# One subtraction moved up GpSimd's queue, and eight spare products on TensorE, in a recurrent layer with experts

## The chip, the cores and the metric

One core of a Trainium2 chip runs the whole program. The metric is device time in microseconds (us), the median of the runs of one kernel. The core's engines work beside each other, each through its own list of instructions in order: TensorE multiplies matrices, VectorE and ScalarE work on elements, GpSimd works on elements and issues indirect DMAs (gathers, scatters), SyncE issues the other DMAs. An engine waits for another by a semaphore.

## The reference

The input is 2 sequences of 2048 tokens with 128 channels. After a layer norm two branches see the same tokens, and the output is `x + s * silu(m)`.

```python
# branch s: recurrent mixing, 16 heads of 8 x 8 state, then a feed-forward block
xx = shift(h) - h                      # h: normed rows; the token before, minus this one
r, k, v, g, w = projections of h + xx * mu_*
decay = exp(-exp(w0 + tanh(xw @ wA) @ wB))
S = decay * S + k v^T                  # over 2048 tokens
o = r . (S + u * k v^T)                # then group norm, gate g, Wo, residual
x = x + gelu(rms(x) @ ffn_w1) @ ffn_w2
# branch m: 16 experts, each takes its 512 best tokens by a sigmoid score
xin = h[topk_ids]; eo = silu(xin @ gw + gb) * (xin @ up_w + up_b)
out.at[topk_ids].add((eo @ down_w + down_b) * score); out += shared expert
```

## The kernel before

The 4096 tokens are 8 segments of 512. The state is held as 8 rows of 128 partitions x 512 tokens (`kvS`, inside the tile that the profile calls `state`). For segment c and row i, a key x value product (`kv`, L461 on GpSimd, L614 on VectorE) fills the row, a scan over the tokens (`scan`, L589, VectorE) turns it into the state, and `r_state` (L598) multiplies it by r.

The program has an opening and a loop. The opening norms and transposes the tokens, finds each expert's 512 tokens by a search, runs the shared expert, and starts segments 0 and 1. It ends when the list of tokens `idx` is ready: GpSimd then gathers expert 0's rows (`gather`, L473, four indirect DMAs per expert), TensorE finishes the last biases (`bias_sum`, L1354 and L1356), and SyncE stores the sums. VectorE waits for these stores to land before it enters the loop.

The loop has stages p = 1 to 7, of 8 steps each; n counts the steps and each is a quarter of an expert. The order in each engine is written out by hand. In stage p, VectorE scans segment p, finishes segment p-1, and mixes the inputs of segment p+2 (`mixes`, L581). TensorE interleaves the expert's products (`expert_step`, L1431 and L1432; `expert_down`, L1443), the projections (L1247), and the turning of gathered rows (`turn_x`, L1422). ScalarE does the activations, among them the silu of each expert step (L1099), and it loads a table when the function changes.

At the head of stage 1 each engine runs:

- VectorE: scan row 0, add up the outputs of segment 0 (`sum_o`, L626), then alternately `r_state` of one row and the scan of the next up to row 3, then the first mix for segment 3, and then `hid_step` 0 and 1 (L784), which make the first half of the hidden layer of expert 0. Pieces of the norm of segment 0 follow (`normalise`, L644).
- TensorE: turn expert 0's rows, center segment 0's outputs (`center_o`, L1265), project v of segment 2, two expert steps, the variance (`var`, L1281), and then expert step 2, which waits for `hid_step` 0.
- GpSimd: gather expert 0, products 3 and 4 of segment 1, gather expert 1, products 5, 6 and 7, wait for the stores, the difference `xx` for segment 3 (`diff`, L453), gather experts 2 and 3.

`diff(c)` waits for `mix_ready` to reach 5c, that is for the last mix of the segment before, and the mixes of segment c wait for it. `xx` is one tile, shared by all segments. The products read `k_sb` and `vb`, the difference reads `hT`; all are in the on-chip memory.

Of the kernel before, what the change touches and what calls it, by code (L numbers as in the profile page):

```python
# [32 lines left out]
NSEG = TOK // SEG  # L33
# [37 lines left out]
def build(nc, d, out):  # L71
    ctx = ExitStack()
    with ctx:
        def sb(name, shape, dt=F32):
            return ctx.enter_context(nc.sbuf_tensor(name, shape, dt))

        def ps(name, shape, dt=F32):
            return ctx.enter_context(nc.psum_tensor(name, shape, dt))

        def sem(name):  # L80
            return ctx.enter_context(nc.semaphore(name))
# [7 lines left out]
        ident = sb("ident", [P, P])  # L89
# [24 lines left out]
        xnT = sb("xnT", [P, NSEG, SEG])  # L114
# [83 lines left out]
        pR = [ps(f"pR{i}", [P, SEG]) for i in range(2)]  # L198
# [36 lines left out]
        def after(engine, sem, n):  # L235

            if n > 0:
                engine.wait_ge(sem, n)
# [37 lines left out]
        dec_made = sem("dec_made")  # L276
# [23 lines left out]
        slotT_used = sem("slotT_used")  # L300
# [44 lines left out]
        def shared_hid(n, f):  # L345

            if n < EARLY:
                return gl[:, 2 * (n % 2) + f, :]
            return xnT[:, n, :] if f else gl[:, n - EARLY, :]
# [13 lines left out]
        with nc.Block() as block:  # L363
# [83 lines left out]
            def _(pool):  # L447
                G = nc.gpsimd

                def diff(c):  # L450

                    after(pool, mix_ready, 5 * c)
                    G.tensor_tensor(xx, hT[:, c, 0:SEG], hT[:, c, 1:SEG + 1], ALU.subtract).then_inc(xx_ready, 1)  # L453

                def kv(c, i):

                    after(pool, carried, 1 if c == 0 else DK * (c - 1) + i + 2)
                    if i == 0:
                        after(pool, v_spread, 16 * c + 16)
                        after(pool, taken["K"], c + 1)  # L460
                    G.tensor_tensor(kvS[:, i, 1:SEG + 1], vb[:, VPOS[i], :], k_sb, ALU.mult).then_inc(kv_ready, 1)  # L461

                def rms_pow(c):

                    after(pool, mse_ready, c + 1)
                    G.tensor_tensor(ms[:, 2, :], ms[:, 1, :], minus_half[:, 0:NB], ALU.pow).then_inc(mpow_ready, 1)

                def gather(e, *blocks):

                    if e >= EP:  # L470
                        after(pool, y_ready, e - EP + 1)
                    for q in blocks:
                        G.indirect_dma_start(xg[e % EP][:, q, :], None, rows[:, :],  # L473
                                             bass.IndirectOffsetOnAxis(ap=idx[:, e * NB + q:e * NB + q + 1], axis=0)
                                             ).then_inc(gathered[e % EP], 16)

                def scatter(e, *blocks):

                    if e < E - 1:
                        after(pool, y_ready, e + 1)  # L480
                    after(pool, dram_written, e * 16 * NB)
                    for q in blocks:
                        if e == E - 1:
                            pool.wait_ge(last_ready, q + 1)
                        G.indirect_dma_start(moe_sum[:, :],  # L485
                                             bass.IndirectOffsetOnAxis(ap=idx[:, e * NB + q:e * NB + q + 1], axis=0),
                                             y[:, e % 2, q, :], None, compute_op=ALU.add).then_inc(dram_written, 16)
# [56 lines left out]
                pool.wait_ge(table_written, TABLE)  # L544
                gather(0, 0, 1, 2, 3)
                kv(1, 3)
                kv(1, 4)
                gather(1, 0, 1, 2, 3)
                kv(1, 5)
# [4 lines left out]

                for p in range(1, NSEG):
                    c, e0 = p + 1, 2 * (p - 1)
                    if p + 2 < NSEG:
                        diff(p + 2)
                    gather(e0 + 2, 0, 1, 2, 3)
                    if p >= 2:  # L560
                        scatter(e0 - 1, 0, 1, 2, 3)
                    gather(e0 + 3, 0, 1, 2, 3)
                    rms_pow(p - 1)
                    scatter(e0, 0, 1)
                    scatter(e0, 2, 3)
# [671 lines left out]
            def _(pe):  # L1237
                X = nc.tensor
# [102 lines left out]
                def bias_sum(c):  # L1341

                    pe.wait_ge(selscore_ready, 1)
                    bank = pG[1] if c == NSEG - 1 else pY
                    if bank is pY:
                        pe.wait_ge(pY_taken, EARLY + c)
                    if c < EARLY:
                        X.matmul(bank[:, :], ident[:, :], xnT[:, c, :], start=True, stop=False)
                    else:
                        pe.wait_ge(shared_hid_ready, 2 * c + 2)  # L1350
                    for b in range(NB):
                        if c >= EARLY:
                            for f in range(2):
                                X.matmul(bank[:, b * P:(b + 1) * P], shared_hid(c, f)[:, b * P:(b + 1) * P],  # L1354
                                         sh_dn[:, f, :], start=(f == 0), stop=False)
                        ins = X.matmul(bank[:, b * P:(b + 1) * P], selscore[:, b * P:(b + 1) * P], down_b[:, c, :],  # L1356
                                       start=False, stop=(c >= EARLY or b == NB - 1))
                    ins.then_inc(pY_made, 1)
# [46 lines left out]
                def spread_list():  # L1405
# [8 lines left out]
                                           start=True, stop=True, tile_position=(0, 32 * c))  # L1414
                    ins.then_inc(idx_made, 1)

                def turn_x(e):

                    after(pe, gathered[e % EP], (e // EP + 1) * 16 * NB)
                    after(pe, y_ready, e - 1)  # L1420
                    for b in range(NB):
                        ins = X.transpose(pY[:, b * P:(b + 1) * P], xg[e % EP][:, b, 0:D], ident[:, :])  # L1422
                    ins.then_inc(xT_made, 1)
# [137 lines left out]
                bias_sum(NSEG - 2)  # L1561
                pe.wait_ge(idx_ready, 1)
                bias_sum(NSEG - 1)
                pe.wait_ge(pY_taken, EARLY + NSEG)
                pe.wait_ge(slotT_used, 1)
                turn_x(0)

                for p in range(1, NSEG):
                    c, fin, going = p + 1, p - 1, p + 1 < NSEG
                    for i in range(DK):  # L1570
                        n = DK * (p - 1) + i
# [5 lines left out]
                        if f == 2:  # L1577
                            turn_x(e + 1)
# [33 lines left out]
                for i in range(DK):  # L1612
                    n = DK * last + i
                    e, f = n // NF, n % NF
                    expert_step(e, f)
                    if i == 0:
                        ff1(last - 1, 1)
                        center_o(last)
                    if f == 0:
                        expert_down(e - 1)  # L1620
                    if i == 1:
                        ff2(last - 1)
                        var(last, (taken["F"], last * NF))
                    if i == 2:
                        turn_x(e + 1)
                    if i == 3:
                        w_out(last, (taken["VAR"], last + 1))
                    if i == 5:
                        turn_h2(last, (taken["FO"], last))
# [66 lines left out]
```

## Time and profile before

| | us |
|---|---|
| median of 3 runs | 526.23 (526.21 to 526.49) |
| the profiled execution | 527.0 |
| span of its profile | 525.2 |
| TensorE busy in the span | 439.3 |
| VectorE busy | 389.2 |
| GpSimd busy | 281.5 |
| ScalarE busy | 274.4 |

The mean granted TensorE clock of the profiled execution is 0.943 of full speed (2.4 GHz). The span runs from the first to the last instruction; the execution's own time lies 1.8 us above it. One matrix product of 4-byte numbers appears as two records. In the rows, `second`, `tmp` and `state` are memory regions that hold several things one after the other.

### The profile page before, as it was taken

How to read it: one execution, taken by the hardware profiler on the slowest of the kernel's cores; microseconds unless marked ns; L12 is line 12 of the kernel's file. 1: busy time of each engine (PE TensorE's matmuls, PEld its weight loads, DVE VectorE, ACT ScalarE, POOL GpSimd, SP SyncE). 2: the span in 40 equal slices, each digit the busy share in tenths (PEclk: the TensorE clock that was granted, in tenths of full speed). 3: DMA queues.
4: the chain of work that ended last, by engine and by line, in shares of the span. 5: the costliest groups of instructions: out<-in, count | busy, mean ns of one | idle time of the engine just before them, and what ended most of it. 6: DMA issues, size and time to landing. Idle time of an engine off the chain costs nothing.

```text
span 525.2 us, 6252 instructions
## 1 busy us (share of the span) xinstructions
PE 439.3 (84%) x2068; PEld 254.8 (49%) x2068; DVE 389.2 (74%) x750; ACT 274.4 (52%) x452; POOL 281.5 (54%) x205
## 2 busy tenths in 40 slices
PE   0847677776685699999999999999999999999850
PEld 0524244342485254565375375455556556656630
DVE  7675487587983969879969978987986985834317
ACT  3568584473111526564753845756486385356333
POOL 3972194146107836385655837638556576624540
PEclk9979879799899789999999999999999999999985
DMA  8301947000125573294357439329438533333249
GB/s 222 96 0 36 237 109 160 1 1 0 41 67 168 140 178 42 81 200 114 74 134 190 72 91 223 50 74 198 116 72 182 147 79 58 91 66 57 33 72 269
DMA packets 46784, 55.70 MB, mean 106 GB/s; under 512 B 4832, under 2 KB 39072, under 8 KB 45728
## 3 DMA queue, kind: packets, MB, share of 16 engines
q1 hardware_dynamic: 35488, 46.38, 33.7%
q0 software_dynamic: 11264, 8.92, 11.4%
q8 instruction: 17, 0.28, 0.2%
q14 instruction: 15, 0.12, 0.1%
HBM read 42.44 MB, written 12.85 MB: 105 GB/s over the span
## 4 chain that ended last, share of the span: by engine, by line
PE 56%; DVE 25%; ACT 8%; issue 5%; DMA 3%; POOL 1%; POOLq 0%; DVEq 0%; SPq 0%; ACTq 0%
PE pY L1443 8%; PE pG L1431 7%; PE pU L1432 6%; PE pR L1247 5%; DVE state L589 5%; PE pR L1315 5%; PE pR L1307 4%; DVE rs L598 3%; ACT tmp L1117 3%; PE pO L1273 3%; DVE mix L581 2%; PE pG L1326 2%; PE pU L1327 2%; PE pY L1478 2%; DVE state L614 2%
## 5 line engine op out<-in xcount | busy, mean ns | idle before, releaser
L485 POOL DMA_INDIRECT moe_sum<-y,idx x64 | 115.3, 1802 | 96.6 <-DVE y L791 80.0
L589 DVE TENSOR_TENSOR_SCAN state<-dec,state 128x512 f32<-128x512 f32 x64 | 94.1, 1470 | 9.9 <-issue 8.7
L1099 ACT ACTIVATE second<-pG,ex_bias 128x512 f32<-128x512 f32 x64 | 44.1, 690 | 69.7 <-PE pU L1432 69.5
L784 DVE SCALAR_TENSOR_TENSOR second<-pU,ex_bias,second 128x512 f32<-128x512 f32 x64 | 47.3, 740 | 35.0 <-PE pY L1443 25.2
L1431 PE MATMUL pG<-second 128*128 128x512 f32 x128 | 69.4, 625 | 4.2 <-DVE second L784 4.1
L1432 PE MATMUL pU<-second 128*128 128x512 f32 x128 | 66.3, 599 | 0.0
L1443 PEld LDWEIGHTS pY<-second 128*128 128x128 f32 x496 | 57.5, 192 | 12.6 <-issue 7.4
L1443 PE MATMUL pY<-second 128*128 128x128 f32 x496 | 58.5, 276 | 3.2 <-issue 1.6
L473 POOL DMA_INDIRECT second<-row_table,idx x32 | 36.3, 1136 | 32.5 <-DVE idx L775 23.4
L598 DVE TENSOR_TENSOR rs<-r,state 128x512 f32<-128x512 f32 x64 | 45.3, 707 | 5.5 <-PE pO L1273 4.9
L473 POOL DMA_INDIRECT tmp<-row_table,idx x32 | 37.4, 1170 | 9.3 <-issue 9.0
L1432 PEld LDWEIGHTS pU<-second 128*128 128x128 f32 x128 | 24.8, 193 | 31.7 <-issue 31.7
L1431 PEld LDWEIGHTS pG<-second 128*128 128x128 f32 x128 | 21.5, 194 | 33.3 <-issue 27.9
L1247 PE MATMUL pR<-mix,w_rkvg 128*128 128x512 f32 x64 | 36.2, 665 | 0.0
L497 POOL TENSOR_TENSOR gl<-second 128x512 f32<-128x512 f32 x12 | 16.3, 1359 | 36.3 <-ACT second L1082 31.8
L1315 PEld LDWEIGHTS pR<-w_f,gl 128*128 128x128 f32 x256 | 29.8, 192 | 4.9 <-issue 3.3
L614 DVE TENSOR_TENSOR state<-state,k_sb 128x512 f32<-128x512 f32 x48 | 31.0, 688 | 0.1
L581 DVE SCALAR_TENSOR_TENSOR mix<-xx,vec,hT 128x512 f32<-128x512 f32 x40 | 30.4, 780 | 0.4
L1315 PE MATMUL pR<-w_f,gl 128*128 128x128 f32 x256 | 30.0, 275 | 0.7 <-ACT gl L1075 0.7
L1307 PE MATMUL pR<-h2T,w_f 128*128 128x512 f32 x64 | 30.1, 593 | 0.0
L1075 ACT ACTIVATE gl<-pR 128x512 f32<-128x512 f32 x32 | 18.4, 596 | 22.1 <-PE pR L1307 22.0
L1117 ACT ACTIVATE tmp<-tmp,thr 128x512 f16<-128x512 f32 x30 | 21.3, 716 | 11.2 <-DVE thr L687 11.2
(196 smaller groups left out, 788.6 us busy)
## 6 DMA issues: line engine op xcount, KB each, us to landing
state<-v_dram SPq DMA_DIRECT2D x8, 2048.0 KB, 12.8
second<-in_ex_gu SPq DMA_DIRECT2D x16, 512.0 KB, 3.8
second<-in_ex_dn SPq DMA_DIRECT2D x16, 256.0 KB, 2.6
row_table<-xa SPq DMA_DIRECT2D x8, 288.0 KB, 9.2
state<-in_x SPq DMA_DIRECT2D x4, 512.0 KB, 5.8
v_dram<-v_sb SPq DMA_DIRECT2D x8, 256.0 KB
moe_sum<-y SPq DMA_DIRECT2D x8, 256.0 KB, 2.3
xa<-in_x SPq DMA_DIRECT2D x8, 256.0 KB, 13.8
```

Source lines behind the costliest of these rows:

```text
L473: G.indirect_dma_start(xg[e % EP][:, q, :], None, rows[:, :], bass.IndirectOffsetOnAxis(ap=idx[:, e * NB + q:e * NB + q + 1], axis=0)).the ...
L485: G.indirect_dma_start(moe_sum[:, :], bass.IndirectOffsetOnAxis(ap=idx[:, e * NB + q:e * NB + q + 1], axis=0), y[:, e % 2, q, :], None, co ...
L589: V.tensor_tensor_scan(kvS[:, i, 1:SEG + 1], dec[c % 2], kvS[:, i, 1:SEG + 1], kvS[:, i, 0:1], ALU.mult, ALU.add).then_inc(scan_done, 1)
L598: V.tensor_tensor(rs[:, i % NRS, :], r_sb[c % 2], kvS[:, i, 0:SEG], ALU.mult).then_inc(rs_ready, 1)
L784: V.scalar_tensor_tensor(hid[:, f, :], pU[f % 2][:, :], ex_bias[:, 1, e * NF + f:e * NF + f + 1], sg[:, f % 2, :], ALU.add, ALU.mult).then ...
L1099: A.activation(sg[:, f % 2, :], pG[f % 2][:, :], ACT.Silu, bias=ex_bias[:, 0, e * NF + f:e * NF + f + 1]).then_inc(sg_ready, 1)
L1247: X.matmul(o[0:LORA, :] if name == "A" else o[:, :], w, mix[:, m, :], start=True, stop=True).then_inc(made[name], 1)
L1307: X.matmul(pR[F_BANK[f]][:, :], w_f1[:, f * P:(f + 1) * P], h2T[:, :], start=True, stop=True).then_inc(made["F"], 1)
L1315: ins = X.matmul(pR[BANK["FO"]][:, b * P:(b + 1) * P], gl[:, f, b * P:(b + 1) * P], w_f2[:, f, :], start=(f == 0), stop=(f == NF - 1))
L1431: X.matmul(pG[f % 2][:, :], wx[:, e % 2, 0, f * P:(f + 1) * P], rhs, start=True, stop=True)
L1432: X.matmul(pU[f % 2][:, :], wx[:, e % 2, 1, f * P:(f + 1) * P], rhs, start=True, stop=True).then_inc(gu_made, 1)
L1443: ins = X.matmul(half[:, b * P:(b + 1) * P], hid[:, f, b * P:(b + 1) * P], wx[:, e % 2, 2, f * P:(f + 1) * P], start=(f == 0), stop=(f == ...
```

## The change

GpSimd issues the difference for segment 3 (`diff(3)`) between products 3 and 4 of segment 1, and no longer at the head of stage 1. The differences for segments 4 to 7 stay at the heads of stages 2 to 5.

TensorE gets eight products of the identity by the first normed tokens, 128x128 by 128x512, into a bank of its accumulator (`pR[0]`) that nobody reads until the next projection overwrites it. They stand behind the last `bias_sum` and ahead of `turn_x(0)`. The wait for `slotT_used` stands ahead of them, the wait for `pY_taken` behind them; `dec_made` is waited for once more.

```diff
                 gather(0, 0, 1, 2, 3)
                 kv(1, 3)
+                diff(3)
                 kv(1, 4)
                 gather(1, 0, 1, 2, 3)
...
                 for p in range(1, NSEG):
                     c, e0 = p + 1, 2 * (p - 1)
-                    if p + 2 < NSEG:
+                    if 1 < p < NSEG - 2:
                         diff(p + 2)
                     gather(e0 + 2, 0, 1, 2, 3)
...
+                def keep_busy(n):
+
+                    pe.wait_ge(dec_made, 3)
+                    for _ in range(n):
+                        X.matmul(pR[0][:, :], ident[:, :], xnT[:, 0, :], start=True, stop=True)
+
...
                 pe.wait_ge(idx_ready, 1)
                 bias_sum(NSEG - 1)
+                pe.wait_ge(slotT_used, 1)
+                keep_busy(8)
                 pe.wait_ge(pY_taken, EARLY + NSEG)
-                pe.wait_ge(slotT_used, 1)
                 turn_x(0)
```

## Rows read from the trace of the kernel before

**Rows 1.** The page's head and its clock row (40 equal slices, tenths)

```profile
span 525.2 us, 6252 instructions
...
PEclk9979879799899789999999999999999999999985
```

**Rows 2.** The chain of waits, 150 to 215 us (start us, us, what)

```profile
164.57 3.28 issue
...
172.53 5.74 DVE state L589
...
181.96 0.67 DVE second L784
...
182.68 2.08 PE pG L1431 x2
184.75 1.71 PE pU L1432 x2
...
207.28 0.86 PE pG L1431 x2
```

**Rows 3.** Stretches: us, busy time of each engine, granted clock, DMA share, GB/s

```profile
140.80:144.20 3.40, 2.92 (x34) 2.40 (x35) 3.40 (x3) 0.00 (x0) 0.00 (x0) 0.50 0.00 0
164.00:168.00 4.00, 0.85 (x7) 0.45 (x5) 0.15 (x1) 1.20 (x2) 3.83 (x4) 1.00 0.73 212
168.10:174.90 6.80, 5.12 (x6) 2.19 (x7) 6.70 (x8) 1.09 (x2) 5.88 (x5) 0.50 0.64 210
175.00:181.70 6.70, 3.59 (x9) 1.32 (x7) 6.56 (x7) 4.57 (x5) 5.93 (x5) 1.00 0.51 106
181.80:188.50 6.70, 5.82 (x10) 2.93 (x11) 3.64 (x6) 3.16 (x4) 5.18 (x6) 0.50 1.03 220
188.60:230.00 41.40, 41.40 (x190) 23.73 (x189) 34.62 (x58) 22.63 (x33) 20.96 (x14) 1.00 0.43 101
```

**Rows 4.** Timeline of VectorE, 167 to 173 us (start, us, what)

```profile
167.85 1.29 DVE L589 TENSOR_TENSOR_SCAN state<-dec,state 128x512 f32<-128x512 f32 x1 [8.70 <-issue]
...
172.53 5.73 DVE L589 TENSOR_TENSOR_SCAN state<-dec,state 128x512 f32<-128x512 f32 x1
```

**Rows 5.** Timeline of GpSimd, 70 to 178 us

```profile
70.17 10.13 POOL L461 TENSOR_TENSOR state<-state,k_sb 128x512 f32<-128x512 f32 x6
...
164.46 2.50 POOL L461 TENSOR_TENSOR state<-state,k_sb 128x512 f32<-128x512 f32 x2
...
171.45 1.00 POOL L473 DMA_INDIRECT second<-row_table,idx  x1 [0.30 <-issue]
172.47 3.70 POOL L461 TENSOR_TENSOR state<-state,k_sb 128x512 f32<-128x512 f32 x3
176.14 1.03 POOL L453 TENSOR_TENSOR xx<-hT 128x512 f32<-128x512 f32 x1
```

**Rows 6.** Timeline of VectorE in the opening, around 72 us

```profile
72.09 2.10 DVE L589 TENSOR_TENSOR_SCAN state<-dec,state 128x512 f32<-128x512 f32 x1
```

**Rows 7.** Timeline of TensorE, 163 to 179 us

```profile
163.84 0.39 PE L1356 MATMUL pG<-second,selscore 128*128 128x128 f32 x2
166.12 0.63 PE L1422 MATMUL pY<-ident,second 128*128 128x128 f32 x4 [1.90 <-DMA second<-row_table,idx]
169.78 2.08 PE L1265 MATMUL pO<-cv,center 128*128 128x512 f32 x2 [3.02 <-DVE cv L626]
...
177.57 1.02 PE L1281 MATMUL pR<-og,headmean 128*128 128x512 f32 x2
```

**Rows 8.** Timeline of ScalarE, 181 to 183 us

```profile
181.77 0.63 ACT L1029 ACTIVATE og<-og 128x512 f32<-128x512 f32 x1
```

**Rows 9.** Line L473, 167 to 172.5 us (gather of expert 1): landing

```profile
DMA to landing us min/median/max: 3.1/4.0/5.2
```

**Rows 10.** TensorE's waits, 183 to 509 us (total us, times, longest)

```profile
PE pG L1431 <- DVE second L784: 4.1, 1, 4.1
PE pO L1273 <- DVE rs L598: 1.9, 3, 1.1
```

## The prediction

> **What bounds the kernel now.** I read the page first: the clock row [rows 1] shows slices under 9 up to the fifteenth (some 197 us) and none from there to the tail, so TensorE loses clock in the opening and at the head of the loop. Then the chain of waits around the change [rows 2]: it comes from the landing of the last store (the "issue" of 3.28 us up to 167.85), runs through VectorE with one piece of 5.74 us, a scan, ends there with `hid_step` 0 at 181.96 + 0.67 = 182.63, and passes to TensorE at 182.68. From there it is TensorE's: in 188.6 to 230.0 it is busy 41.40 of 41.40 us at full clock [rows 3]. From 183 to 509 us its longest single wait, after the 4.1 us that end at 182.68, is 1.1 us [rows 10]. So a microsecond won at 182.68 should reach the end, and one won on TensorE before 178 is worth nothing by itself. The first question is why VectorE gets to `hid_step` 0 only at 181.96, the second what clock TensorE has after it.
>
> VectorE's timeline answers the first [rows 4]. A scan takes 1.29 us at 167.85 and 5.73 us at 172.53. The longer one asks 0.06 us after GpSimd began products 5, 6 and 7 (172.47, 3.70 us), which the difference follows without a pause (176.14, 1.03 us) [rows 5]. GpSimd's run ends at 177.17, the scan at 178.26, so 1.09 us later, nearly a whole scan. The scan stood still while GpSimd ran four instructions.
>
> The stretches answer the second [rows 3]: the granted clock is 0.50 (1.2 GHz) in 168.1 to 174.9 and again in 181.8 to 188.5, each time after TensorE idled. It turned rows at 166.12 between two idle times and started again at 169.78, and it idled from 178.59 to 182.68 [rows 2, 7].
>
> **The change part by part.** *The difference leaves GpSimd's run.* At its new place it stands between products 3 and 4, which now run 164.46 to 166.96 [rows 5] with VectorE idle until 167.85. I take its 1.03 us there, so product 4 ends at 167.98, 0.13 us into VectorE's first scan. A scan that waits so ends 1.09 us behind GpSimd, as read above: 169.07 against 169.14 now, no loss. What the difference waits for (the mixes of segment 2) was finished before the list of tokens, so the new place adds no wait.
>
> Behind it, product 4, the gather of expert 1, products 5 to 7, the gathers of experts 2 and 3 and SyncE's spreading of v (which waits for product 7) are queued. The gather starts 1.0 us later, and its issues wait for some of VectorE's operations, so I put products 5 to 7 at 173.5 to 174.5. Gather 1's rows land at most 5.2 us after issue [rows 9]; issued by 174.5 they are there by 179.7, and TensorE turns them after expert step 2, after 182. What the gathers of experts 2 and 3 lose (1 to 2 us) is covered, as these rows are turned four expert steps and more behind expert 1's.
>
> VectorE now meets a run of three instead of four. A scan that asks just after its start costs 3.70 - 0.06 + 1.09 = 4.73 us instead of 5.73. The run may meet `r_state` instead of the scan; the time lost is then about the same, since the three run back to back either way. Bounds: if the first scan also loses to an issue of gather 1 (1.0 us, [rows 5]), nothing is won; if VectorE takes turns with the products, more is. I take 1.0 us, and `hid_step` 0 ends at 181.6.
>
> At this place a rule speaks for taking turns. In the opening a scan at 72.09 took 2.10 us [rows 6] inside a run of six products [rows 5]: it waited for one, and the six were stretched to 10.13 us. The Trainium skill, "SBUF — State Buffer", section "SBUF: two separate sides", says that VectorE and GpSimd hold their shared pair of ports for a whole instruction while the other blocks, and whichever starts first gets it. By one product of waiting (3.70 / 3 = 1.23) the scan of rows 4 would have taken 1.23 - 0.06 + 1.09 = 2.3 us, and it took 5.73; so I go by the row. By the rule, scan, `r_state` and mix would wait for one product each, `hid_step` 0 would end some 0.4 us sooner than I say, and the time be 523.6; I give that 0.1 of the forecast's chance.
>
> *The spare products.* The trace has no such idle-filling product, but the same shape: 0.86 us at full clock, 1.71 at half [rows 2]. They start when `bias_sum` is issued, about 164.06 [rows 7], and the clock is 1.00 there [rows 3]. Eight are 6.9 us, to 170.9, instead of idling. `turn_x(0)` moves from 166.12 to 170.9 and costs 0.44. Then center, v and two expert steps, six products, are 5.2 us at full clock, and the variance 0.9: TensorE is through at 177.4, against 178.59 now. So the spare products cost nothing while the clock holds: the five microseconds by which the rows turn later come back in the stretch that ran at 0.50. ScalarE gets its silu inputs and the variance about 1.1 us earlier, so the group norm's factor (ends 182.40, [rows 8]) comes at about 181.3. `normalise` follows the two `hid_step` and would need it at 182.2; without this part it would be the next thing late. The bounds: at half clock throughout the eight cost 13.7 us, at full clock 6.9.
>
> *The clock after the restart.* TensorE idles from 177.4 to 181.65, as long as now, so I expect the level to fall again. Now it fell at 181.8, 0.9 us ahead of the restart, and came back at 188.5 after 5.8 busy us [rows 3]. The first low stretch also began with TensorE idle, and lasted as long (6.8 us, 5.1 busy). The third, 140.8 to 144.2, is half as long, and TensorE was at work in it from near its start (2.92 of 3.40 us). With the restart at 181.65, just where the level fell, I take the short form: 3.4 us at half clock lose 1.7 us, where 5.9 now lose 2.95. That is 1.25 us more. Bounds: the level comes back where it does now (then half of the 1.0 us is lost too), or it doesn't fall at all (2.95 us won).
>
> A rule bears on this. The Trainium skill, "TensorE: Matmul & The Clock Gate", section "What's actually happening", says that the point at which the clock returns is not tied to the kernel's start and differs between runs of one kernel. By it either form can come in any run, and the mean gain would be smaller. The three times of before, within 0.28 us, show no such spread.
>
> *Sum*: 1.0 + 1.25 = 2.25 us. The profiled execution's 527.0 (span 525.2) becomes 524.75. The median lies 0.77 under that execution: 526.23 - 2.25 = 524.0.
>
> **The rivals.** *No measurable change.* The clock comes back at 188.5 whatever happens before; the 1.0 us is then worth 0.5, since its work is done at half clock: 525.7. Or the first scan loses to the gather: 526.2. For it: both low stretches that began in an idle time were the long form. Against: in the new order TensorE starts earlier in it.
>
> *A larger gain.* The level doesn't fall, or VectorE gets away between products 5 and 6 and TensorE restarts before it falls: 1.0 + 2.95 = 3.95 us, 522.3. For it: the opening's scan [rows 6]. Against: an idle time of 4.1 us was enough now, and the new one is hardly shorter.
>
> *Slower.* The spare products meet a low clock. TensorE must be through the variance when `hid_step` 0 ends: 181.65 against 177.4, so 4.2 us of room. Beyond 6.9 + 4.2 = 11.1 us for the eight, each microsecond moves expert step 2. At half clock they take 13.7 us, to 177.8; turning 0.9 and seven products at 1.71 follow, and step 2 starts at 190.6 instead of 182.68, from then on at full clock (2.95 back): 4.9 us slower, 531.1. For it: TensorE lost its clock at 168.1 and at 140.8 in the trace. Against: at 164 it is at 1.00 and the products leave no idle time. A smaller form is a queue behind gather 1 moved into the spreading of v.
>
> **How the numbers follow.** About 0.2%, 1.05 us, is what a measurement of this kernel tells from no change. Forecast 0.44, its own range 523.3 to 525.1; no measurable change 0.28; larger gain 0.14; slower 0.14. Faster is 0.44 + 0.14 = 0.58, within 0.28, slower 0.14. The range from 522.0 to 526.8 holds the forecast, no change and about half of the larger gain.
>
> **What would show it.** In the profile after: the difference at about 165.7; the longest scan of stage 1 about 1 us shorter than 5.73, with no GpSimd run of four beside it; clock 1.00 through 168 to 175; center at about 171.4; variance done near 177.4; expert step 2 at 181.6, and a low stretch behind it of some 3.4 us. I am wrong if the restart doesn't move (then another wait of VectorE holds it), if the low stretch keeps its 6.8 us, or if TensorE, at 188.6 to 230 without a pause now, has new gaps that give the gain back.

## The result and the profile after

The changed kernel takes 525.0 us (median of 20 runs, 521.31 to 526.45) against 526.38 (20 runs, 521.93 to 528.06); the ratio is 0.9963, 95% interval 0.9945 to 0.9981, so 1.0 to 2.9 us less. The profiled execution took 526.19 us with a span of 524.4, against 527.0 and 525.2. The forecast was 524.0, 2.25 less than the median it was made against. The times of one kernel come in two groups some 4 us apart: 6 of the 20 runs of the changed kernel lie between 521.3 and 522.0 and the others between 524.0 and 526.5, and 2 of the 20 of the kernel before lie near 522 and the others between 525.1 and 528.1.

VectorE's timeline of the changed kernel, 167 to 183 us (start, us, what), the answer to [rows 4]:

```profile
167.83 1.29 DVE L590 TENSOR_TENSOR_SCAN state<-dec,state 128x512 f32<-128x512 f32 x1 [8.74 <-issue]
...
172.50 1.28 DVE L590 TENSOR_TENSOR_SCAN state<-dec,state 128x512 f32<-128x512 f32 x1
...
174.61 4.73 DVE L590 TENSOR_TENSOR_SCAN state<-dec,state 128x512 f32<-128x512 f32 x1
...
180.85 1.41 DVE L785 SCALAR_TENSOR_TENSOR second<-pU,ex_bias,second 128x512 f32<-128x512 f32 x2
```

GpSimd's timeline beside it, the answer to [rows 5]:

```profile
165.62 1.04 POOL L453 TENSOR_TENSOR xx<-hT 128x512 f32<-128x512 f32 x1
166.62 1.26 POOL L461 TENSOR_TENSOR state<-state,k_sb 128x512 f32<-128x512 f32 x1
...
174.54 3.71 POOL L461 TENSOR_TENSOR state<-state,k_sb 128x512 f32<-128x512 f32 x3
```

The difference now runs while VectorE is idle. One scan still stands beside a run of GpSimd, now the scan of row 3, and it takes 4.73 us: it asks 0.07 us after the run's start and ends 1.09 us after its end. `hid_step` 0 starts at 180.85, where it started at 181.88.

TensorE's timeline, the answer to [rows 7], and the stretches that answer [rows 3]:

```profile
163.99 7.03 PE L1422 MATMUL pR<-xnT,ident 128*128 128x512 f32 x16
170.86 0.60 PE L1429 MATMUL pY<-ident,second 128*128 128x128 f32 x4
171.30 1.02 PE L1266 MATMUL pO<-cv,center 128*128 128x512 f32 x2
...
176.45 1.02 PE L1282 MATMUL pR<-og,headmean 128*128 128x512 f32 x2
181.65 2.07 PE L1438 MATMUL pG<-second 128*128 128x512 f32 x2 [4.18 <-DVE second L785]
```

```profile
168.10:174.90 6.80, 6.80 (x20) 3.21 (x19) 6.63 (x11) 1.68 (x3) 5.88 (x5) 1.00 0.56 197
...
180.40:187.10 6.70, 5.45 (x10) 2.76 (x11) 4.02 (x6) 3.44 (x5) 5.36 (x5) 0.50 1.05 237
188.60:230.00 41.40, 41.40 (x190) 23.73 (x189) 35.37 (x59) 23.20 (x33) 22.07 (x15) 1.00 0.45 104
```

The spare products end at 170.86, the clock stays at 1.00 through 168 to 175, the variance ends at 177.47, and TensorE restarts at 181.65. Then comes a low stretch of the long form, some 6.8 us and not 3.4. From 188.6 on TensorE is busy throughout, as before [rows 3], and apart from the one at the restart (4.2 us now) its waits in 182 to 509 us are the same as before: no new wait takes the gain back. The last products of the program show it, before and then after:

```profile
503.48 3.84 PE L1315 MATMUL pR<-w_f,gl 128*128 128x128 f32 x32 [0.69 <-ACT gl L1075]
```

```profile
502.28 3.84 PE L1316 MATMUL pR<-w_f,gl 128*128 128x128 f32 x32 [0.69 <-ACT gl L1076]
```

They start 1.20 us earlier. The span is only 0.8 us shorter, as what follows their start took 22.1 us in this execution and 21.7 in the one before.

A point that is comparable between kernels is the weighting by r of segment 2 (`weigh_own`, which writes `ruk`): it needs TensorE's projection and ScalarE's copy behind the restart. Counted from the start of the list of tokens it sums up the head of stage 1 and leaves the opening out.

| kernel | median us (runs) | profiled us | list of tokens | `hid_step` 0 | weighting by r | list to weighting |
|---|---|---|---|---|---|---|
| before | 526.38 (20) | 527.0 | 158.74 | 181.88 | 190.47 | 31.73 |
| after | 525.0 (20) | 526.19 | 158.67 | 180.85 | 189.27 | 30.60 |
| after_again | 524.85 (12) | 525.12 | 158.52 | 180.69 | 188.07 | 29.55 |
| diff_only | 524.02 (12) | 524.81 | 158.59 | 180.79 | 188.15 | 29.56 |
| products_only | 526.09 (12) | 527.28 | 158.79 | 182.06 | 190.59 | 31.80 |
| sixteen | 529.21 (12) | 529.99 | 159.57 | 183.45 | 192.57 | 33.00 |
| interleave | 524.16 (12) | 524.59 | 158.88 | 180.78 | 188.16 | 29.28 |
| run_ahead | 524.69 (12) | 524.77 | 158.23 | 180.49 | 187.81 | 29.58 |
| dve_kv8 | 521.91 (7) | 521.69 | 158.44 | 176.83 | 184.55 | 26.11 |
| dve_kv0 | 521.77 (12) | 521.79 | 157.88 | 176.26 | 184.86 | 26.98 |
| dve_kv6 | 520.82 (6) | 520.88 | 158.69 | 177.08 | 184.46 | 25.77 |
| early2 | 520.66 (8) | 517.28 | 154.78 | 171.04 | 180.16 | 25.38 |
| early5 | 519.35 (6) | 520.6 | 159.46 | 174.28 | 183.40 | 23.94 |

The times from list to weighting are of one execution each. From the weighting to the end of the span all thirteen profiles take 334.6 to 335.6 us, so what the head wins reaches the end to within 1 us.

The kernel before, run again beside the others on their chips, had medians of 526.11 (35 runs), 526.52 (26) and 526.23 (17); the ratios below are against these.

### The profile page after: what moved, and what is told of

Its sections match the earlier page's. It is cut to its first block, busy times and chain, and to the rows that moved or that the text cites. A ratio compares the mean times of both kernels' runs of the same rounds, so it can differ in the third digit from the quotient of the medians.

```text
span 524.4 us, 6285 instructions
## 1 busy us (share of the span) xinstructions
PE 442.9 (84%) x2084; PEld 257.0 (49%) x2084; DVE 389.4 (74%) x750; ACT 274.3 (52%) x452; POOL 281.9 (54%) x205
## 4 chain that ended last, share of the span: by engine, by line
PE 56%; DVE 25%; ACT 8%; issue 5%; DMA 3%; POOL 1%; POOLq 0%; DVEq 0%; SPq 0%; ACTq 0%
PE pY L1450 8%; PE pG L1438 7%; PE pU L1439 6%; PE pR L1248 5%; DVE state L590 5%; PE pR L1316 5%; PE pR L1308 4%; DVE rs L599 3%; ACT tmp L1118 3%; PE pO L1274 3%; DVE mix L582 2%; PE pG L1327 2%; PE pU L1328 2%; DVE state L615 2%; PE pY L1485 2%
## 5 line engine op out<-in xcount | busy, mean ns | idle before, releaser
L590 DVE TENSOR_TENSOR_SCAN state<-dec,state 128x512 f32<-128x512 f32 x64 | 93.0, 1454 | 9.9 <-issue 8.7
L473 POOL DMA_INDIRECT second<-row_table,idx x32 | 37.5, 1172 | 33.6 <-DVE idx L776 24.6
L473 POOL DMA_INDIRECT tmp<-row_table,idx x32 | 36.6, 1143 | 9.3 <-issue 8.7
L1248 PE MATMUL pR<-mix,w_rkvg 128*128 128x512 f32 x64 | 35.1, 647 | 0.0
L1076 ACT ACTIVATE gl<-pR 128x512 f32<-128x512 f32 x32 | 18.3, 596 | 22.1 <-PE pR L1308 22.1
L1118 ACT ACTIVATE tmp<-tmp,thr 128x512 f16<-128x512 f32 x30 | 21.3, 715 | 12.1 <-DVE thr L688 12.1
```

Of the source, the lines that this page charges most:

```text
L590: V.tensor_tensor_scan(kvS[:, i, 1:SEG + 1], dec[c % 2], kvS[:, i, 1:SEG + 1], kvS[:, i, 0:1], ALU.mult, ALU.add).then_inc(scan_done, 1)
L1248: X.matmul(o[0:LORA, :] if name == "A" else o[:, :], w, mix[:, m, :], start=True, stop=True).then_inc(made[name], 1)
```

## The experiments

### Which of the two parts pays

**diff_only**, the changed kernel without the spare products:

```diff
                 pe.wait_ge(slotT_used, 1)
-                keep_busy(8)
```

> The difference for segment 3 at its new place, no spare products. Theory (the gain is the shorter run of GpSimd beside VectorE's scan, 1.1 us at the restart of TensorE): the scan that took 5.73 us takes 4.73, hid_step 0 ends at 181.6 and TensorE restarts at 181.65 as with both parts; the clock is low in 168 to 175 as before, the variance ends at 178.6, and the norm factor comes 0.2 us after VectorE asks for it. Time between 0.5 and 1.5 us under the kernel before, within 1 us of the kernel with both parts. Rival (the gain is the clock that the spare products keep up): no gain, within 0.3 us of before.

Measured: 524.02 us, ratio to before 0.9981 (0.9948 to 1.0015). That is 2.1 us under the kernel before by the medians, more than the 0.5 to 1.5 expected, and 1.0 by the ratio. The interval is too wide to decide by time; the profile decides. VectorE's timeline and two stretches of it:

```profile
174.53 4.74 DVE L590 TENSOR_TENSOR_SCAN state<-dec,state 128x512 f32<-128x512 f32 x1
...
180.79 1.40 DVE L785 SCALAR_TENSOR_TENSOR second<-pU,ex_bias,second 128x512 f32<-128x512 f32 x2
182.30 0.75 DVE L645 SCALAR_TENSOR_TENSOR og<-pO,vec,og 128x512 f32<-128x512 f32 x1
```

```profile
168.00:174.70 6.70, 5.03 (x6) 2.18 (x7) 6.53 (x11) 1.08 (x2) 5.77 (x5) 0.50 0.59 193
181.60:184.90 3.30, 3.30 (x4) 1.39 (x5) 2.09 (x3) 1.94 (x3) 2.44 (x3) 0.50 0.90 194
```

The scan and `hid_step` 0 are where they are with both parts, although the clock is at 0.50 in 168.0 to 174.7. `normalise` starts 1.51 us behind `hid_step` 0, and 1.32 in the changed kernel: 0.2 us is all that the missing products cost, and it doesn't reach the weighting by r: 29.56 us behind the list here and 29.55 in after_again, whose clock behind the restart was much the same.

**products_only**, the spare products with the difference at its old place:

```diff
                 kv(1, 3)
-                diff(3)
...
-                    if 1 < p < NSEG - 2:
+                    if p + 2 < NSEG:
```

> Eight spare products, the difference at its old place. Theory: the clock stays at 1.00 through 168 to 175 and the variance ends at 177.4, but VectorE's scan still takes 5.73 us and hid_step 0 ends at 182.6; TensorE idles 5.2 us and restarts at 182.68. Time within 0.5 us of before. Rival (the clock kept up is what pays): 1 to 2 us under before, with the restart earlier than 182.

Measured: 526.09 us, ratio 1.0009 (0.998 to 1.0039). VectorE's timeline, then TensorE's:

```profile
172.69 5.75 DVE L589 TENSOR_TENSOR_SCAN state<-dec,state 128x512 f32<-128x512 f32 x1
```

```profile
176.58 1.02 PE L1281 MATMUL pR<-og,headmean 128*128 128x512 f32 x2
182.86 2.08 PE L1437 MATMUL pG<-second 128*128 128x512 f32 x2 [5.25 <-DVE second L784]
```

TensorE is through at 177.60 at full clock, and waits 5.25 us for VectorE. In the profiles the change's gain is there with the moved difference alone (29.56 us from list to weighting) and gone with the spare products alone (31.80): here these only lengthen a wait. Whether they cost something is not shown: diff_only's median lies 0.8 to 1.0 us under those of the changed kernel, within the spread.

### What the low stretch behind the restart is worth, and the spread

**after_again** is the changed kernel once more.

> The changed kernel once more, to see which low stretches of the clock another execution has. Theory (low stretches fall at other points of the work from one execution to the next, and their number and length carry the spread of 5 us): where the profiled execution differs in time from the 526.19 us profiled so far, its low stretches differ as well, about 0.5 us for each us of low clock with TensorE at work; VectorE's scan takes 4.73 us and TensorE restarts at 181.65, give or take what the opening's clock moves. Rival (the spread has another cause): the same low stretches at another time.

Measured: 524.85 us; the profiled execution took 525.12. Its stretches behind the restart, and VectorE's row of the weighting by r in it:

```profile
182.30:185.60 3.30, 3.30 (x8) 1.76 (x7) 1.49 (x3) 0.98 (x3) 2.69 (x3) 0.50 1.09 238
185.70:190.00 4.30, 4.30 (x20) 2.34 (x22) 2.30 (x4) 2.22 (x4) 3.12 (x3) 1.00 0.94 203
```

```profile
188.07 0.75 DVE L634 SCALAR_TENSOR_TENSOR ruk<-r,vec,k_sb 128x512 f32<-128x512 f32 x1 [2.00 <-ACT r L1017]
```

It restarted as before (181.49), but the clock was low for 3.4 us from 182.3 and not for 6.8 from 180.4. From list to weighting it took 29.55 us, against 30.60 in the first profile of the same program: the form of the stretch is worth 1.05 us, and either form comes.

The other profiles show both forms too. The low stretch behind the restart is long in the kernel before and in products_only, and short in diff_only, interleave and run_ahead, so with the difference at its new place one of five is long. That the earlier restart brings the short form is not shown by so few. The runs without a profile fit two forms: of the 14 slower runs of the changed kernel, the six with a mean granted clock of 0.952 or more took 524.06 to 525.29 us, the eight with 0.949 or less 525.23 to 526.45.

### How much room there is for spare products

**sixteen** has `keep_busy(16)` for `keep_busy(8)`.

> The changed kernel with sixteen spare products. The sum of the prediction leaves 4.2 us of room behind the eight; sixteen end at 177.7 and the variance at 184.3, 2.6 us later than the restart of the changed kernel. Theory: expert step 2 starts at 184.3 without an idle time ahead of it, so at full clock; what the later start costs (2.6 us) is about paid back by the low stretch that does not come (1.7 to 2.95 us): within 1.0 us of the changed kernel, with the clock at 1.00 from 150 us to the tail. Rival (the low stretch behind the restart costs nothing that counts): 2.6 us slower than the changed kernel.

Measured: 529.21 us, ratio to before 1.0071 (1.0039 to 1.0102), so some 4 us over the changed kernel: both expectations were too low. The clock was 1.00 from 165 to 230 us, and expert step 2 started at 185.10, 25.5 us after the list, as worked out (23.0 in the changed kernel). The rest is ScalarE's timeline:

```profile
184.44 0.69 ACT L1100 ACTIVATE second<-pG,ex_bias 128x512 f32<-128x512 f32 x1 [1.03 <-PE pU L1439]
185.15 1.28 ACT L1017 ACT_TABLE_LOAD   x1
186.45 0.69 ACT L1017 ACTIVATE og<-pR,vec 128x512 f32<-128x512 f32 x1
187.15 1.28 ACT L1030 ACT_TABLE_LOAD   x1
188.45 0.63 ACT L1030 ACTIVATE og<-og 128x512 f32<-128x512 f32 x1
189.09 1.28 ACT L1100 ACT_TABLE_LOAD   x1
190.39 0.69 ACT L1100 ACTIVATE second<-pG,ex_bias 128x512 f32<-128x512 f32 x1
...
191.45 0.60 ACT L1017 ACTIVATE k_sb<-pR 128x512 f32<-128x512 f32 x1
191.93 0.61 ACT L1017 ACTIVATE r<-pR 128x512 f32<-128x512 f32 x1
```

Behind the silu of expert step 1 stand three table loads and the two functions of the group norm, 5.26 us in which ScalarE can't take the next silu. TensorE had finished expert step 2 at 186.98, and its silu came at 190.39; the copies of k and r, for which the weighting by r waits, stand behind that, though TensorE had finished both projections at 189.17. The weighting comes 33.00 us behind the list, 2.40 and 3.45 us later than in the two profiles of the changed kernel.

### Why the scan waits

**interleave** puts a DMA of gather 1 between any two products:

```diff
-                gather(1, 0, 1, 2, 3)
-                kv(1, 5)
-                kv(1, 6)
-                kv(1, 7)
+                gather(1, 0)
+                kv(1, 5)
+                gather(1, 1)
+                kv(1, 6)
+                gather(1, 2)
+                kv(1, 7)
+                gather(1, 3)
```

> The changed kernel with products 5, 6 and 7 each between two of the four DMAs of gather 1, and not behind the last of them. If a waiting scan is let in between two instructions of GpSimd that are not both element work, the scan of 4.73 us is gone: none of VectorE's operations at the head of stage 1 loses more than one product (1.2 us), and hid_step 0 starts up to 2 us ahead of 180.85. If a product right behind a gather's DMA always goes ahead of VectorE, the same 3.4 us are lost in three pieces and hid_step 0 starts at 180.5 to 181. In both cases TensorE's restart follows hid_step 0 by 0.8 us, and the time by as much.

Measured: 524.16 us (ratio 0.9949, 0.9928 to 0.9969). VectorE's timeline, then GpSimd's:

```profile
169.76 2.15 DVE L602 TENSOR_TENSOR rs<-r,state 128x512 f32<-128x512 f32 x1
...
173.32 1.58 DVE L602 TENSOR_TENSOR rs<-r,state 128x512 f32<-128x512 f32 x1
...
176.31 1.58 DVE L602 TENSOR_TENSOR rs<-r,state 128x512 f32<-128x512 f32 x1
...
180.78 0.74 DVE L788 SCALAR_TENSOR_TENSOR second<-pU,ex_bias,second 128x512 f32<-128x512 f32 x1
```

```profile
168.25 1.80 POOL L473 DMA_INDIRECT second<-row_table,idx  x1 [0.16 <-issue]
170.06 1.29 POOL L461 TENSOR_TENSOR state<-state,k_sb 128x512 f32<-128x512 f32 x1
```

No scan is long now, but three `r_state` of 0.69 us took 2.15, 1.58 and 1.58: 3.24 us lost in three pieces, against 3.45 in one. `hid_step` 0 starts at 180.78, so the second expectation was met. The products are paid for at either place. The second and the third `r_state` asked while a product was running; the first asked at 169.76, during the issue of a DMA, and the product that began only at 170.06 still went ahead of it.

**run_ahead** has products 5 to 7 ahead of gather 1.

```diff
                 kv(1, 4)
-                gather(1, 0, 1, 2, 3)
                 kv(1, 5)
                 kv(1, 6)
                 kv(1, 7)
+                gather(1, 0, 1, 2, 3)
```

> The changed kernel with products 5, 6 and 7 ahead of gather 1, so that GpSimd runs product 3, the difference and products 4 to 7 in one go from 164.4 to about 171.7, and VectorE's first scan asks at 167.8, in the middle. If a run without a DMA in it is not broken by a waiting scan, the first scan ends at about 172.7 (4.9 us), no later scan waits, and hid_step 0 starts at 181.0, as in the changed kernel. If VectorE and GpSimd take turns, as in the opening, no scan takes over 2.6 us, the run is stretched, and hid_step 0 starts 0.5 us or more ahead of 180.8.

Measured: 524.69 us (ratio 0.9968, 0.9938 to 0.9998). VectorE's row and GpSimd's run:

```profile
167.42 4.79 DVE L590 TENSOR_TENSOR_SCAN state<-dec,state 128x512 f32<-128x512 f32 x1 [8.77 <-issue]
```

```profile
166.19 4.93 POOL L461 TENSOR_TENSOR state<-state,k_sb 128x512 f32<-128x512 f32 x4
```

The run is not broken, though the scan asks in the middle of it: the first scan waits for three products, to the end of the run at 171.12 and 1.09 us more. No DMA stands right ahead of these three products, so it isn't one that lets GpSimd go on. Why VectorE got its turn after each product in the opening [rows 6] stays open.

### Taking the products away from GpSimd

**dve_kv8** makes products 3 to 7 on VectorE, which waits 8.7 us for the stores:

```diff
                 gather(0, 0, 1, 2, 3)
-                kv(1, 3)
                 diff(3)
-                kv(1, 4)
                 gather(1, 0, 1, 2, 3)
-                kv(1, 5)
-                kv(1, 6)
-                kv(1, 7)
...
                 idx_out()
+                v.wait_ge(kv_ready, DK + 3)
+                for i in range(3, DK):
+                    after(v, carried, i + 2)
+                    V.tensor_tensor(kvS[:, i, 1:SEG + 1], vb[:, VPOS[i], :], k_sb, ALU.mult).then_inc(kv_ready, 1)
                 for t in sum_set:
                     v.wait_ge(t, 16 * NSEG // 2)
```

> Products 3 to 7 of segment 1 on VectorE, 0.69 us each, in the 8.7 us in which it waits for the stores; GpSimd keeps the gathers and the difference; eight spare products as in the changed kernel. Theory (VectorE stands still beside GpSimd's element work): no scan at the head of stage 1 takes over 2 us, hid_step 0 starts at about 177.4 and TensorE restarts at 178.2, less than 1 us after the variance, so the clock does not fall; ScalarE is the next one late, as its table for silu is back only at 182.6: the weighting by r of segment 2 starts at 184.5 instead of 188.1 to 189.3. Time 3 to 5 us under the changed kernel. Rival (something else holds the restart, or VectorE loses as much to the DMAs of gathers 1 to 3): within 1 us of the changed kernel.

Measured: 521.91 us, ratio 0.9916 (0.9886 to 0.9946), 3.1 us under the changed kernel by the medians. VectorE's timeline:

```profile
158.77 3.09 DVE L932 TENSOR_TENSOR state<-state,k_sb 128x512 f32<-128x512 f32 x5
...
174.05 1.27 DVE L585 TENSOR_TENSOR_SCAN state<-dec,state 128x512 f32<-128x512 f32 x1
...
176.83 1.40 DVE L780 SCALAR_TENSOR_TENSOR second<-pU,ex_bias,second 128x512 f32<-128x512 f32 x2
181.09 0.75 DVE L640 SCALAR_TENSOR_TENSOR og<-pO,vec,og 128x512 f32<-128x512 f32 x1 [2.85 <-ACT og L1029]
```

The five products cost 3.1 us of idle time, no scan is held, `hid_step` 0 is 18.4 us behind the list instead of 22.2, and TensorE restarts after 0.4 us of idle time without a low stretch. Now VectorE waits 2.85 us for ScalarE's group norm. The theory holds, with the time at the near end of the 3 to 5 us expected: with GpSimd's products gone and the difference in VectorE's idle time, the rest of the wait is won, and ScalarE's table loads are the next bound.

**dve_kv0** and **dve_kv6** are dve_kv8 without spare products and with six.

> As dve_kv8 (products 3 to 7 of segment 1 on VectorE in its idle time), without spare products. Theory (once VectorE is no longer held, TensorE and ScalarE set the pace, and there the spare products count): the clock falls at about 168 and TensorE is through the variance at 178.3 instead of 177.2, ScalarE's factor for the group norm comes at 182.0 instead of 181.05, its table for silu 1 us later, and the weighting by r of segment 2 starts about 1 us later after the list of tokens than the 26.1 us of dve_kv8. Time 0.5 to 1.5 us over dve_kv8. Rival (the spare products are worth nothing here too): within 0.3 us of dve_kv8 at that place.

> As dve_kv8 with six spare products. They end 1.7 us sooner, just ahead of the outputs of segment 0 that TensorE centers, which are there at 169.2. Theory (ScalarE's chain of table loads behind expert step 1 sets the pace): everything up to silu's table is 1.5 us sooner than in dve_kv8, and the weighting by r of segment 2 starts 24.6 us after the list of tokens instead of 26.1. Rival: the pace is set by VectorE, 26.1 us as before.

Measured: dve_kv0 26.98 us from list to weighting and 521.77 us, dve_kv6 25.77 and 520.82, against 26.11 and 521.91. So in the one profile of each the products now count, by 0.87 us between none and eight. The 0.5 to 1.5 us expected in time are not to be seen: the median of dve_kv0 lies 0.14 us under that of dve_kv8. With six the table for silu is back at 180.89, 22.2 us behind the list instead of 23.9, but TensorE idled 2.1 us and the clock was low from 178.3 to 181.6, so only 0.3 of the expected 1.5 us is left. The expectation had left out TensorE's idle time.

### A kernel that beats both

**early2** also moves VectorE's wait for the stores to the place where it first writes the stored buffer, and has two spare products; **early5** has five.

```diff
                 idx_out()
...
-                for t in sum_set:
-                    v.wait_ge(t, 16 * NSEG // 2)
...
                     after(v, y_made, e + 1)
+                    if e < 2:
+                        v.wait_ge(sum_set[e], 16 * NSEG // 2)
```

The kernel that the first expectation calls the one before it is dve_kv8.

> As the kernel before it in this list, with two spare products, and with VectorE's wait for the stores moved to where it first writes the stored buffer (the scaling of expert 0's and 1's results). Theory: VectorE starts the scans at about 162.7 instead of 167.8, and from then on the gathered rows (166.1) and ScalarE's chain set the pace: TensorE centers segment 0 at about 166.6, is through the variance at 172.7, ScalarE's silu table is back at 177.8, and the weighting by r of segment 2 starts at about 180. Time 6 to 9 us under the changed kernel. Rival (the stores or the weights are needed at that place anyway): no more than 1 us under the kernel before it in this list.

> As early2 with five spare products, so that TensorE, which idled 2.5 us ahead of the first turn there and lost its clock for 3.4 us, is busy until the gathered rows are in. Theory: no low stretch between the list of tokens and the end of stage 1, and the weighting by r of segment 2 starts 23.7 us after the list of tokens instead of 25.4; the time 1 to 2 us under early2 with the opening alike. Rival: the low stretch comes all the same, or ScalarE does not gain by it: 25.4.

Measured: early2 520.66 us and 25.38 us from list to weighting, where I had expected some 21.3: the gathered rows were turned only 9.7 us behind the list, TensorE had idled 2.5 us ahead of that, and its clock was low from 165.9 to 169.2. The time is 4.3 us under the changed kernel, not the 6 to 9 expected. early5 fills that idle time: no low stretch from 145 to 200 us, 23.94 us (expected 23.7), and 519.35 us, ratio to before 0.988 (0.9829 to 0.9931). By its median it is the fastest kernel of the study, though the intervals of early2, dve_kv6 and early5 overlap. Here, in one profile of each, the spare products do pay: 1.4 us between two and five.

early2's profiled execution has another trait: its list of tokens came at 154.8 us, in the others between 157.9 and 159.6. The opening is the same in them up to there. Stretches of its opening, and of that of after_again:

```profile
72.00:79.00 7.00, 5.79 (x29) 3.81 (x30) 6.75 (x16) 5.59 (x11) 7.00 (x5) 1.00 0.00 0
```

```profile
73.10:79.80 6.70, 5.74 (x21) 4.74 (x22) 6.26 (x10) 5.19 (x12) 6.70 (x5) 0.50 0.00 0
```

TensorE kept its clock in a part of the search where the twelve others lost it. early2 lost it in other parts instead, so that the mean granted clock from 20 to 154.7 us is 0.90 in both: not how long the clock was low would make the difference, but where. That this makes the two groups of times fits this one profile; for the other runs it is not shown.

## Why the prediction was right, and where it was not

- **The difference leaves the run: right, to 0.1 us.** The scan took 4.73 us, the first scan lost nothing, products 5 to 7 ran at 174.54, and `hid_step` 0 ended at 181.60. The profiles of diff_only and products_only show that the 1.0 us at the restart is this step's alone.
- **Spare products cost nothing: right for TensorE's path.** The variance ended at 177.47 (177.4 worked out). But the sum named them as what keeps the next thing from being late, and diff_only shows that this is 0.2 us.
- **The clock after the restart: right in size, wrong as a certainty.** The sum charged the short low stretch, 1.25 us, in full. From `hid_step` 0 to the weighting by r it took 8.59 us before, 7.38 in after_again with the short form (1.21 less), and 8.42 in the first profile with the long one (0.17 less). So the term holds where the short form comes, and in the first profile the prediction's own sign of being wrong, a stretch that keeps its 6.8 us, came true: 526.19 us, where 524.75 was worked out. The bound for that case was wrong as well: the level did not come back where it did before, as the whole stretch lay 1.4 us earlier, and none of the 1.0 us was lost.
- **The median is right in part by luck.** It moved by 1.38 us and not by 2.25; the ratio's 1.95 lies between. It lies 0.1 us inside the end of the forecast's own range (523.3 to 525.1), and where it lies depends on how many executions had which form and fell into which group, of which the sum has nothing.
- **The weighing of the clock rule against three times failed.** I held against it that three runs lay within 0.28 us. 20 runs of the same kernel spread over 6.1 us, and in two executions of the changed kernel the clock was back 28.4 and 27.1 us behind the list. The Trainium skill ("TensorE: Matmul & The Clock Gate", section "What's actually happening") says that the point of return differs between runs of one kernel. The trace agrees with it.
- **The price in the slower rival failed.** Its 4.2 us of room, counted for TensorE alone, gave the place of expert step 2 in sixteen: 25.5 us behind the list against 23.0. But ScalarE's three table loads follow the same products, and their result was wanted only 0.9 us after it came (181.28 against 182.17). Eight more products, 6.9 us, moved the silu of expert step 2 from the 185.47 of the changed kernel to 190.39 (0.9 us of it is a later opening), and the median rose by some 4 us.
- **One wait was left out.** Behind the restart TensorE's longest wait in the kernel before is not of 1.1 us [rows 10] but of 1.6, which ends at 495.39. It is the same in the changed kernel, so nothing in the sum hangs on it.
- **Taking turns: not in stage 1.** The unbroken run held in run_ahead as well. In interleave two `r_state` waited for the product that was running. The Trainium skill ("SBUF — State Buffer", section "SBUF: two separate sides") says that whichever of the two starts first holds the shared ports for the whole instruction. These two agree with it. But one product passed the first `r_state`, which had asked 0.30 us before it, and three products in a row passed a waiting scan (4.73 and 4.79 us): more happens here than one hold for one instruction.

## What to carry to other kernels

Element work on GpSimd beside VectorE's scans can cost VectorE nearly its whole length, so look at what VectorE does at that moment: here three products of 3.7 us held it for 3.4 us on its path, and all five, made by VectorE, cost 3.1 us in its idle time. A filler on TensorE paid here only where TensorE's and ScalarE's chain was the late one, and its room is set by every engine that follows it, table loads included. Judge a step by a distance inside the profile when the executions themselves spread by more than the effect.

## What the runs showed of the hardware

A run of two-input element instructions on GpSimd is not always shared with VectorE: in stage 1 a scan waited for three (4.73 and 4.79 us) and four (5.73 and 5.75) in a row, whether it asked 0.07 us after the run's start or in the middle, and in the opening for one at a time (2.10 us). GpSimd's issues look held up in turn: that of an indirect DMA, 0.94 us elsewhere, took 1.80 us twice in dve_kv8 and ended within 0.04 us of an `r_state` (173.97 and 173.94, 176.08 and 176.04). The same program's TensorE clock fell for 3.4 us in one execution and for 6.8 in another at the same place in its work. In sixteen three table loads of ScalarE took 1.28 us each, and the next function began 0.02 us behind each of them.
